# Two gated cross-attention blocks put whole into one branch, with the first maxima of a walk moved among the queries and its last sums and inverses among the projected products

**Profile.** How to read it: one execution, slowest core, us unless ns; L and a number is a source line. 1 busy time by engine, 2 the same in 40 slices (tenths; PEclk the granted TensorE clock), 3 DMA queues, 4 the chain that set the end, 5 groups by cost and what they waited for, 6 DMA issues and landing times.

```text
span 1498.1 us, 20649 instructions
## 1 busy us (share of the span) xinstructions
PE 1414.9 (94%) x7850; PEld 738.8 (49%) x7851; DVE 908.5 (61%) x1429; ACT 583.7 (39%) x878; POOL 554.1 (37%) x385
## 2 busy tenths in 40 slices
PE   6979899999999979998989899998999899999998
PEld 3446555555555544445653355554344355555344
DVE  6887766666666607312256688886424678887440
ACT  1263466666666642003433344443133234434131
POOL 1630488888888870000001244450001045542000
PEclk9989999999999999999999999999999999999999
DMA  7001532323232204007550011100032001110000
GB/s 270 1 1 34 148 84 73 89 68 103 55 103 59 57 1 188 0 0 304 200 183 3 12 40 39 39 26 3 1 119 69 0 27 39 47 43 2 2 0 25
DMA packets 45030, 95.73 MB, mean 64 GB/s; under 512 B 6860, under 2 KB 28892, under 8 KB 44908
## 3 DMA queue, kind: packets, MB, share of 16 engines
q1 hardware_dynamic: 44912, 94.21, 20.4%
HBM read 72.04 MB, written 0.97 MB: 49 GB/s over the span
## 4 chain that ended last, share of the span: by engine, by line
PE 84%; DVE 8%; POOL 3%; issue 2%; ACT 2%; DMA 0%; SPq 0%; ACTq 0%; POOLq 0%; DVEq 0%
PE psum L1640 23%; PE psum L2148 10%; PE psum L1881 5%; PE psum L1857 5%; PE psum L1831 4%; PE psum L2089 4%; PE psum L1814 3%; PE psum L2120 3%; PE psum L2140 3%; PE psum L1800 3%; POOL XN L701 3%; PE psum L2143 2%; PE psum L2141 2%; PE psum L2142 2%; DVE WA L1328 2%
## 5 line engine op out<-in xcount | busy, mean ns | idle before, releaser
L1328 DVE TENSOR_REDUCE WA<-psum 112x2 f32<-112x1000 f32 x192 | 229.8, 1200 | 89.9 <-PE psum L1831 89.9
L701 POOL TENSOR_TENSOR XN<-XN,WBZ 125x896 f32<-125x896 f32 x128 | 266.8, 2084 | 16.8 <-POOL XN L701 0.9
L1041 ACT ACTIVATE WA<-psum,y_bias 125x448 f32<-125x448 f32 x192 | 121.2, 634 | 201.8 <-PE psum L2143 200.8
L923 ACT ACTIVATE WBZ<-psum 125x896 f32<-125x896 f32 x192 | 175.5, 915 | 43.9 <-PE psum L1857 33.2
L2148 PE MATMUL psum<-WA,ctxN 125*128 125x448 f32 x384 | 178.7, 548 | 0.9 <-ACT WA L1041 0.7
L732 POOL TENSOR_TENSOR XN<-const,y_max 112x896 bf16<-112x896 f32 x32 | 75.2, 2351 | 263.0 <-DVE y_max L1536 190.7
L1536 DVE CUSTOM_DVE_ANT_0 XA<-psum,WA 112x375 bf16<-112x375 f32 x240 | 125.3, 541 | 46.9 <-PE psum L2120 45.8
L723 POOL TENSOR_SCALAR ctxT<-ctxT 128x375 f32<-128x375 f32 x32 | 56.2, 1756 | 252.4 <-ACT std L796 249.8
L1857 PE MATMUL psum<-R 100*125 100x224 f16 x768 | 110.6, 266 | 0.0
L1549 DVE RECIPROCAL WBZ<-WBZ 128x224 f32<-128x224 f32 x68 | 104.9, 1545 | 0.1
L1857 PEld LDWEIGHTS psum<-R 100*125 100x125 f16 x768 | 78.9, 135 | 28.3 <-issue 25.0
(11 more groups left out here) (254 smaller groups left out, 2344.9 us busy)
## 6 DMA issues: line engine op xcount, KB each, us to landing
R<-WA SPq DMA_DIRECT2D x192, 93.8 KB, 2.2
WA<-in_ctxT SPq DMA_DIRECT2D x14, 750.0 KB, 4.2
ctxT<-in_ctxT SPq DMA_DIRECT2D x11, 750.0 KB, 4.0
ctxN<-in_ctx SPq DMA_DIRECT2D x32, 192.0 KB, 2.5
ctxT<-in_ctxT SPq DMA_DIRECT2D x32, 187.5 KB, 2.4
R<-in_ctx SPq DMA_DIRECT2D x7, 768.0 KB, 8.3
R<-in_ctxT SPq DMA_DIRECT2D x7, 750.0 KB, 6.9
WA<-in_ctx SPq DMA_DIRECT2D x6, 768.0 KB, 6.8
```

What stands on the lines that cost most here:

```text
L701: nc.gpsimd.tensor_tensor(z_sum[b % 2][0:TK, :], first[0:TK, :], z_p[t % 4][0:TK, :], ALU.add)\
L923: nc.scalar.activation(z_p[t % 4][0:TK, :].rearrange("p (k n) -> p k n", k=2), psum[0:TK, s:s + 2, 0:2 * GC], ACT.Exp, scale=float(CHD0) * ...
L1041: nc.scalar.activation(y_pT[t][0:TK, g * HALF:(g + 1) * HALF], bank[2 + u % 3][0:TK, 0:HALF], ACT.Exp, bias=y_bias[0:TK, bass.ds(b * NT + ...
L1328: V.tensor_reduce(z_mx[0:PR, r:r + 3:2, c], psum[0:PR, lo:lo + 2, 0:PC], AX_X, ALU.max)\
```

**Starting point.**

| | us |
|---|---|
| median of 3 runs | 1500.37 (1499.33 to 1503.16) |
| the profiled execution | 1499.86 |
| its span in the trace | 1498.1 |
| PE (TensorE matmul) busy | 1414.9 (94%) |
| DVE (VectorE) busy | 908.5 (61%) |
| ACT (ScalarE) busy | 583.7 (39%) |
| POOL (GpSimd) busy | 554.1 (37%) |
| chain that ended last, by engine | PE 84%, DVE 8%, POOL 3%, issue 2%, ACT 2% |

**Reference program.**

```python
def _L2_xattn_ref(x, media, media_mask, ..., Wq, Wkv, Wo, attn_gate, ..., W1, W2, ff_gate):   # and _L3, the same
    qn = layernorm(x, ln_q_g, ln_q_b)
    q = qn @ Wq * scale
    k, v = jnp.split(media @ Wkv, 2, axis=-1)          # 16 heads of 64
    ...
    sim = jnp.einsum('bhid,bhjd->bhij', q, k)
    sim = jnp.where(media_mask[:, None, None, :], sim, neg_inf)
    attn = jax.nn.softmax(sim, axis=-1)
    out = jnp.einsum('bhij,bhjd->bhid', attn, v)
    ...
    x = x + jnp.tanh(attn_gate) * (out @ Wo)
    h = layernorm(x, ln_ff_g, ln_ff_b)
    h = jax.nn.gelu(h @ W1, approximate=False) @ W2
    x = x + jnp.tanh(ff_gate) * h
    return x
```

**Patch.**

1. On every engine all the code of both gated blocks (and of what stands right ahead of them: the last scaling of the block before on VectorE, the first query mean on TensorE) becomes one function `gated(walk)`. It is written out twice, once with the loop and once with the straight walk, under one pair of branches. Before, the pair of branches stood around the walk alone, once in each of the two blocks.
2. The eight score tiles of sequence 0 and their row maxima are made within the second half of the queries, one behind each of m = 0 to 5 and two behind m = 6, in banks 6 and 7 where banks 0 and 1 held them.
3. The first diagonal waits for the last query product instead of the last product with the key weights, and the first turned scores of a step wait for the diagonal only before the last of their four matmuls.
4. The last denominators are made within the first `projected`, behind its first product, and inverted behind m = 2 and m = 4. Before the first projected product TensorE waits for the output rows of the first eight sequences only.
5. ScalarE takes one exponential of a 128 x 1 tile within the second half of the queries, at m = 5.

```diff
-        def walks(eng, more, step):
-
+        def one_chunk_each(eng, step):
+
+            for b in range(B):
+                step(b, b % SLOTS, b < B - 1, b < B - 2, b < B - 3, False)
+
+        def both_ways(eng, more, gated):
+
+            with eng.If(more > 0):
+                gated(over_batches)
             with eng.If(more < 1):
-                for b in range(B):
-                    step(b, b % SLOTS, b < B - 1, b < B - 2, b < B - 3, False)
-            with eng.If(more > 0):
-                over_batches(eng, step)
+                gated(one_chunk_each)
...
         (GpSimd)
-                emptied(pool, ("qk", l, 1, HEADS - 1))
-                diagonal(0, 0)
-                walks(pool, more, step)
+                    emptied(pool, ("q", l, 1, XT - 1))
+                    diagonal(0, 0)
+                    walk(pool, step)
+
+            both_ways(pool, more, gated)
...
         (ScalarE)
-                queries(l, 1, {})
+                    queries(l, 1, {5: lambda: nc.scalar.activation(cmax[:, 0:1], eps6[:, :], ACT.Exp)})
...
         (VectorE)
+            steps = list(step)
+
+            def gated(walk):
+                step[:] = steps
...
-                queries(l, 1, {})
-
-                def maximum(b, p, j):
+                    def maximum(b, p, j, first=0):
                     wait_at(dve, "x2_scores", PAIRS * (l * B + b) + j + 1)
-                    V.tensor_reduce(y_max[p][0:PR, j:j + 1], bank[j % 2][0:PR, 0:CK], AX_X, ALU.max)\
+                        V.tensor_reduce(y_max[p][0:PR, j:j + 1], bank[first + j % 2][0:PR, 0:CK], AX_X, ALU.max)\
                         .then_inc(sem("x2_rowmax"), 1)
+
+                    def early(*js):
+                        return lambda: [maximum(0, 0, j, 6) for j in js]
+
+                    queries(l, 1, {0: early(0), 1: early(1), 2: early(2), 3: early(3), 4: early(4), 5: early(5),
+                                   6: early(6, 7)})
...
-                for j in range(PAIRS):
-                    maximum(0, 0, j)
-                walks(dve, more, batch)
-                denominators(B)
-                for g in range(2):
-                    invert(B, g)
-                projected(l, 0, {})
+                    walk(dve, batch)
+                    projected(l, 0, {0: lambda: denominators(B), 2: lambda: invert(B, 0), 4: lambda: invert(B, 1)})
...
         (TensorE)
-                queries(l, 1, {})
+                    c = chunk_word(pe, 0)[2]
+
+                    def early(*js):
+                        return lambda: [maxima(0, 0, c, j, 6) for j in js]
+
+                    queries(l, 1, {0: early(0), 1: early(1), 2: early(2), 3: early(3), 4: early(4), 5: early(5),
+                                   6: early(6, 7)})
...
-                    def turned(u):
-                        if u == 0:
-                            wait_at(pe, "x2_diag", l * B + b + 1)
-                        wait_at(pe, "x2_expd", at + u + 1)
-                        turned_scores(b, s, u).then_inc(sem("x2_st"), 1)
+                        def turned(u):
+                            wait_at(pe, "x2_expd", at + u + 1)
+                            turned_scores(b, s, u, l * B + b + 1 if u == 0 else None).then_inc(sem("x2_st"), 1)
...
                 emptied(pe, ("qk", l, 1, HEADS - 1))
-                c = chunk_word(pe, 0)[2]
-                for j in range(PAIRS):
-                    maxima(0, 0, c, j)
-                walks(pe, more, step)
-                denominators(B)
-                wait_at(pe, "x2_out", 2 * B * (l + 1) + 2)
-                wait_at(pe, "x2_den", (B + 1) * (l + 1) + 1)
-                projected(l, 0, {})
+                    walk(pe, step)
+                    wait_at(pe, "x2_out", 2 * (B * l + HB) + 2)
+
+                    def last_denominators():
+                        denominators(B)
+                        wait_at(pe, "x2_out", 2 * B * (l + 1) + 2)
+
+                    projected(l, 0, {0: last_denominators})
+                    wait_at(pe, "x2_den", (B + 1) * (l + 1) + 1)
                     projected(l, 1, {1: lambda: forward_mean(l, 0), 3: lambda: half_variance("nf", l, 0)})
...
+            both_ways(pe, more, gated)
```

More of the change, by code:

```diff
@@ L580, in _ @@
             more = entry(sp, T_MORE, MORE)
[L582 to L626, removed]
+            def gated(walk):
+                for l in range(2):
+                    def first_chunk(b, s, mask):
+                        c = entry(sp, T_LIST + b, CHUNKS - 1)
+                        chunk(b, c, s, f"x2_in{s}")
+                        if mask:
+                            load(y_mask[0:PR, s, 0:CK], bias_rows[b:b + 1, bass.ds(c * CK, CK)].to_broadcast([PR, CK]),
+                                 f"x2_mask{s}")
+                    sp.wait_ge(sem("x2_pv"), PARTS * B * l + PARTS)
+                    if l == 0:
+                        sp.wait_ge(sem("bias_kept"), 16)
+                    for b in range(3):
+                        first_chunk(b, b, b > 0)
+                    if l == 0:
+                        sp.wait_ge(sem("block_done"), 1)
+                    else:
+                        emptied(sp, ("ff2", 0, 1, 1))
+                    load(x_w1, a["x_w1"][bass.ds(l, 1)].rearrange("o (k p) m -> p (o k) m", p=P), "xff_in")
+                    load(x_w2, a["x_w2"][bass.ds(l, 1)].rearrange("o (k p) m -> p (o k) m", p=P), "xff_in")
+                    def step(b, s, nxt, nxt2, nxt3, several):
+                        if nxt3:
+                            wait_at(sp, "x2_pv", PARTS * (l * B + b) + PARTS)
+                            first_chunk(b + 3, (s + 3) % SLOTS, not several)
+                        def extra(x, i):
+                            wait_at(sp, "x2_pv", PARTS * (l * B + b + 1) + PARTS)
+                            extra_step(sp, x, 0)
+                            chunk(b, entry(sp, T_LIST + i * B + b, CHUNKS - 1), s, "x2_more_in")
+                            extra_step(sp, x, EXTRA)
+                        if several:
+                            over_extras(sp, l, b, more, extra)
+                    walk(sp, step)
+                    if l == 0:
+                        sp.wait_ge(sem("wo_ready"), 4)
+                        attention_weights(1)
+                dst = out.rearrange("(k p) t -> p k t", p=P)
+                for h in range(2):
+                    emptied(sp, ("ff2", 1, h, KD - 1))
+                    sp.dma_start(dst[:, :, half(h)], X[:, :, half(h)]).then_inc(sem("out_done"), 16)
@@ L627, in _ @@
+            both_ways(sp, more, gated)
             sp.wait_ge(sem("out_done"), 32)
@@ L716, in _ @@
             ident_rows = ident[0:PR, 0:PR].rearrange("p (o n) -> p o n", o=1).to_broadcast([PR, PAIRS, PR])
[L718 to L750, removed]
@@ new lines, in gated, with keys @@
+            def gated(walk):
+                for l in range(2):
+                    def keys(b, s):
+                        wait_at(pool, f"x2_in{s}", 8 * (b - s) + LANDED + LANDED * (B // SLOTS) * l)
+                        nc.gpsimd.tensor_scalar(ctxT[s], ctxT[s], UP, None, ALU.mult).then_inc(sem("x2_scaled"), 1)
+                        wait_at(pool, "x2_scaled", l * B + b + 1)
+                        nc.gpsimd.tensor_copy(y_k[:, s, 0, 0:CK], ctxT[s]).then_inc(sem("x2_high"), 1)
+                        wait_at(pool, "x2_high", l * B + b + 1)
@@ L756, in extra @@
[L756 to L764, removed]
-                emptied(pool, ("qk", l, 1, HEADS - 1))
-                diagonal(0, 0)
-                walks(pool, more, step)
+                            .then_inc(sem("x2_diag"), 1)
@@ L770, in _ @@
+                    pool.wait_ge(sem("nq_std"), 2 * l + 2)
+                    keys(0, 0)
+                    keys(1, 1)
+                    emptied(pool, ("q", l, 1, XT - 1))
+                    diagonal(0, 0)
+                    walk(pool, step)
+            both_ways(pool, more, gated)
         @block.scalar
@@ L1031, in hidden @@
                         between[m]()
[L1033 to L1036, removed]
-                queries(l, 1, {})
[L1039 to L1052, removed]
-                        if u == 0:
[L1055 to L1063, removed]
-                        for u in range(PARTS):
[L1065 to L1071, removed]
-                    if several:
-                        over_extras(act, l, b, more, extra)
-                    for g in range(2):
-                        wait_at(act, "x2_pv", PARTS * (l * B + b) + 2 * PARTS - 1 + g)
-                        nc.scalar.activation(y_out[:, bass.ds(b, 1), g * HALF:(g + 1) * HALF]
-                                             .rearrange("p b n -> p (b n)"), bank[5 + g][:, 0:HALF], ACT.Copy)\
-                            .then_inc(sem("x2_out"), 1)
-                walks(act, more, step)
-                square("nf", l, 0)
-                root("nf", l, 0)
-                hidden(l, 0, {2: lambda: square("nf", l, 1), 3: lambda: root("nf", l, 1)})
```

(173 more changed lines are left out.)

311 lines of the change are left out of this document (122 added, 189 removed).

**Estimate beforehand.** The prediction took TensorE, with 84% of the chain of waits, to bound the kernel. From 1500.4 us it took 11.6 for the starts and 11 for the ends, added 1.3 for the entry: 1479 us, range 1473 to 1487.

**Effect.** Change in run time: -1.7%.

| | before | after |
|---|---|---|
| median, us | 1501.07 | 1473.84 |
| lowest to highest of 4 | 1499.33 to 1503.16 | 1473.18 to 1476.38 |
| ratio, 95% interval | | 0.9825 [0.9809, 0.9841] |
| profiled execution | 1499.86 (span 1498.1) | 1476.38 (span 1474.6) |

The account below looks back on a forecast made before the run.

Parts of the forecast that it names:

- The start of a walk: At each block's walk start: 8.0 us go, pairs cost 3.2, table load and clock may give 1; net 5.8 us.
- The pairs: Eight pairs of score matmuls lengthen the queries, where TensorE has no idle time: about 0.4 us each, 3.2 us.
- The start again: At a walk's start: with maxima and diagonal done among the queries, turned scores start where score tiles started, saving 8.0 us.
- The end of a walk: From attended rows to first product with Wo: 5.0 us a block removed, plus about 1 us in the second block.
- The entry: Ahead of both gated blocks: one jump near 2.3 us, VectorE idle only 1.00 us, so about 1.3 us is added.
- Inside the walks: Between the walks' two ends: the change leaves TensorE's work as it was, so no gain there.
- The way to end slower: Early maxima delay emptying of query banks, 2 us per m; doubled code makes engines wait: about 1508 us, chance 0.02.

**Why the prediction came out as it did.**

The main cause of the measured 27.2 us is idle and slow time of TensorE taken away at both ends of the two walks. From the end of the last query product to the first denominators it took 15.8 us in each block before and 4.8 and 6.4 us after; from the end of the last attended rows to the first product with Wo it took 7.7 and 7.9 us before and 2.3 us after. No single part carries it. Putting one part back into the changed kernel (1473.84 us) cost 9.7 us for the eight score tiles and maxima of the first sequence, 7.3 us for the waits for the diagonal, 6.0 us for the branch around each walk, 5.5 us for the last sums and inverses, and 1.1 us, inside the spread, for the early table load. These add up to 29.6 us where 27.2 were gained; each of these medians carries some 3 us either way, so the difference of 2.4 us says nothing.

The forecast, 1479 us with a range of 1473 to 1487, has the right direction and holds the time, near its lower edge. In part that is luck, as errors of both signs stand in its sum. In the profiled executions, counted from VectorE's memset ahead of the gated blocks, the starts gave 6.8 and 6.9 us (forecast 5.8 each), the ends 5.3 and 5.5 us and 1.2 us behind the second (5.0 each and 1), the walks themselves 1.0 and 0.5 us (nothing), and the entry took 2.2 us (1.3). Point by point:

**The start of a walk: right mechanism, too small.** The prediction put the turned scores where the score tiles had started, took off 3.2 us for eight pairs of score matmuls that lengthen the queries, and came to 5.8 us a block. The stretch from the first query product to the first denominators fell from 62.5 to 55.7 us in the first block, and the like stretch of the second from 161.9 to 155.0 us: 6.8 and 6.9 us, in spite of 1.6 us lost to the lower clock at the entry in the first and 1.5 us at the walk's start in the second. With the branch back around each walk, where that loss was absent in both blocks, the same stretches were 54.1 and 153.5 us, 8.4 us less than before each time. Three terms were mis-sized. The turned scores start 1.83 us behind the end of the last query product, not 2.84 us, where the score tiles had started. The pairs cost 2.2 us, not 3.2 (from the start of the second half's first query products to that of its last ones it is 21.3 us instead of 19.1). And the first step became 2.0 us shorter (4.95 to 2.96 us from its first turned scores to its denominators), where 1 us had been set down for this and the clock. The clock is seen in the busy times of each engine in a stretch, of before and then of after, from 836 to 852 us of both executions, around the walk's start (it is not the same work, as after the change the queries still run in the first 5 us of it):

```profile
836.00:852.00 16.00, 13.06 (x43) 6.18 (x44) 7.95 (x18) 3.08 (x4) 4.19 (x4) 0.79 0.00 1
```

```profile
836.00:852.00 16.00, 14.15 (x60) 7.12 (x59) 11.51 (x28) 7.43 (x13) 4.20 (x4) 1.00 0.00 0
```

The columns are the stretch, its length, PE, PEld, DVE, ACT and POOL busy with their counts, the granted clock, the share of DMA and GB/s. The granted clock rises from 0.79 (a mean of the two levels, 1.2 and 2.4 GHz) to 1.00: before, 2.84 us of idle time ahead of the score tiles and 2.47 us for the diagonal stood ahead of the turned scores, after it is 1.83 us. In the second block of the same execution the clock did fall, and the first step took 4.57 us:

```profile
1184.00 0.58 PE L2167 MATMUL psum<-R,XB 128*125 128x448 f16 x1
```

**The start again: part of what the prediction gave to the moved maxima is due to the waits.** It took for granted that the diagonal would be ready. It is, since GpSimd now waits for the last query product and no longer for VectorE's last work on the products with the key weights. With the old waits and all else changed, TensorE stood idle for 3.64 instead of 1.83 us ahead of the turned scores, the first step took 4.5 us in both blocks, and the kernel took 1481.2 us. With the maxima alone put back it took 1483.6 us, so neither part gives the whole without the other. How much the GpSimd wait and TensorE's wait before the fourth matmul each give at the start was not measured.

**The end of a walk: right in its mechanism, close in its size.** Forecast were 5.0 us a block and 1 us more behind the second; from the end of the attended rows to the first product with Wo it went from 7.7 and 7.9 us to 2.3 us, 5.3 and 5.5 us less, and the rest of the second block from 100.3 to 99.1 us. That the 2.5 us of issue ahead of the last denominators were the jump over the loop's code is shown: with the branch moved outside and nothing else changed, those denominators followed within 0.11 us, and the stretch was 5.28 us. The 1.2 us in the rest of the second block have another source: before, its first product with Wo ran at the lower clock for 3.02 us, and the same product took 1.77 us in the first block. The rest of the second block took 99.1 us in all seven other kernels. One of these keeps the jump but moves the sums, and two keep the sums in their old place but not the jump, so the loss went as soon as either was changed; the prediction set its 1 us down without a reason.

```profile
1397.77 3.02 PE L2089 MATMUL psum<-XA,WA 128*128 128x448 f32 x4 [0.18 <-DVE XA L1486]
```

And the two causes at a walk's end, the jump and the place of the sums, don't simply add up:

| from the attended rows' end to the product with Wo, us, block 1 / block 2 | last sums behind the walk | among the projected products |
|---|---|---|
| jump at each walk's end | 7.7 / 7.9 | 6.7 / 7.4 |
| no jump there | 5.3 / 5.3 | 2.3 / 2.3 |

Moving the sums gives 1.0 and 0.5 us while the jump is there, and 2.9 us when it is gone. In the first block the jump leaves TensorE idle for 2.58 us, and the three groups behind it then took 4.73 us of busy records at the lower clock instead of 2.81 us.

**The entry: the step that failed.** The prediction took 1.3 us for one jump at the entry, on VectorE alone. VectorE's wait did grow by 1.2 us (1.00 to 2.19). What it left out is TensorE: its first products of the block came later, at the lower clock (2.28 and 2.87 us for groups that had taken 1.74 and 1.67 us). The group ahead of them, which VectorE waits for, lost 1.0 us in the same way (3.23 for 2.28 us). Against the kernel with a branch around each walk the entry cost 2.2 us up to the first query product (the 1.2 and the 1.0 us) and 1.6 us more behind it, 3.8 us in all. It can be less: with the branch moved outside and nothing else changed it cost 1.7 us up to the first query product, and the products behind it took the same 1.74 and 1.67 us as before. The single branch paid in either case: in the changed kernel it cost 3.8 us once and gave 4.3 and 5.0 us at the walks' ends, and alone it took the kernel from 1501.6 to 1496.75 us.

**Inside the walks: missed.** The prediction said that they stay as they were. From the first denominators to the last attended rows they took 184.9 and 185.2 us instead of 185.9 and 185.6; with the old waits for the diagonal they took 185.7 and 185.9 us again. The three kernels that wait for a step's diagonal before the first turned matmul took 185.6 to 186.0 us a walk, the five that wait before the fourth 184.9 to 185.4 us; so that wait is worth up to 1 us a walk.

**The way to end slower didn't come.** It had VectorE's early maxima delay the query banks by 2 us for each of eight products. One round of the second half took 2.92 us (822.51 to 825.43 between its query products) instead of 2.65 us before (826.93 to 829.58), 0.27 us more.

One thing stays open: the part of the kernel ahead of the gated code, which nobody changed, took 765.6 to 769.7 us in the eight profiled executions, 1.7 us more after than before. No run was made to explain it. A second open point is the order of the two versions: together with the branch's place the change put the loop first, so that the straight walk is jumped to and not fallen out of. A branch around each walk with the loop first would move the jump to the walk's start; whether that would do as well was not measured.

**What to carry to other kernels.**

The jump over the loop's code stalled TensorE for 2.5 to 2.8 us here, and the matmuls behind it paid again at the lower clock; where a branch repeats around such a body, try one branch around all of it, and let its jump fall where the engines wait anyway. When the ends of a pipeline are filled with the neighbour stage's work, look at the waits that hold the first consumer too: here the kernel lost 9.7 us without the moved maxima and 7.3 us without the new waits. When two causes lie in one gap, measure all four combinations, since neither one's gain alone is its share of the whole.

**What the runs showed of the hardware.**

- A jump over the loop's code cost TensorE 2.5 to 2.8 us of issue at a walk's end (2.52 and 2.70 us before, 2.58 and 2.79 us with the moved sums and a branch around each walk); with the branch outside 0.11 us was left. ScalarE stood 2.07 us at the same place before. At the entry of the changed kernel VectorE lost 1.2 us beyond the 1.00 us that it had waited anyway. The Trainium skill, on the page "Runtime: NRT & Kernel Launch", section "Instruction fetch mechanics", says that a taken branch with its target outside the fetched window has to wait for a DMA fetch of that page; a stall that stays away when the code falls through, as it did here, agrees with it. The Trainium skill's page "Advanced Engine Details and Errata", section "Control Flow Timing", gives about 51 ns for a branch and 108 ns for compare-and-branch; the jump measured here took over twenty times as long, and the measured 2.5 us decides. No run here has a branch to code close by.
- Idle time of 2.6 us on TensorE was followed by groups that took 1.7 to 1.9 times as long (1.68 and 1.77 us for 0.97 and 0.92 us). Before, after 2.52 us, the denominators still ran in 0.97 us and only the eight matmuls behind them were slow (3.17 us for 1.73). After 1.83 us of idle time the clock fell in one block (0.58 us a record for 0.35, from 1184.0 us on) and not in the other. So kernels that stall alike can differ by 1.6 us in one place. The Trainium skill's page "TensorE: Matmul & The Clock Gate", section "Part 1: The HAM clock gate", says that the gate itself has only two settings, half and full rate. Before, the granted clock was 0.79 over the 16 us around the first walk's start, in which records of the same matmul took 0.35 or 0.58 us; that agrees with a mix of the two.
